# Handing the front over to attention: first key blocks loaded early, result stored by an accumulating DMA, semaphores cleared earlier

## The edit

The large tile that attention uses for keys, values and probabilities, the ring of query tiles and three small masks now exist from the beginning of the program, and the front keeps its input and some temporaries in that tile. Keys are laid out by block, so that a block covers two chunks of front input that are no longer needed; the front fills them with ones and issues the loads of blocks 0 and 1 in its seventh and eighth rounds. The front no longer waits for its own last stores; attention waits for them before it loads its constants, in its third unit. VectorE waits for the constants only before the first norm of the routing. The front writes x1 into the output, and the final stage adds its result there by an accumulating DMA from GpSimd's queue; the load of x1, the addition on GpSimd and the store from SyncE go. Semaphores of attention and experts are cleared by GpSimd inside the final stage, those of the front later in attention. In the front, one buffer goes (its value is written in place), and ScalarE applies the first norm after the gate's tanh instead of before it.

```diff
+def load_block(sp, q, raw, ring, qk_d, v_d, ahead):
+    loaded = (ahead["load_a"], ahead["load_b"])[q % 2]
+    cols = slice(q * CHUNK, (q + 1) * CHUNK)
+    qk = qk_d.rearrange("s q p n -> s (q p) n")
+    for parts, row in ((Q_PARTS, 0), (K_PARTS, D)):
+        dst = keys_of(raw, q).rearrange("p (a n) -> p a n", a=PAIRS) if row else queries_of(ring, q)
+        for b in range(2):
+            for r, part in enumerate(parts):
+                rows = slice(b * ROW_TILE + r * HD, b * ROW_TILE + (r + 1) * HD)
+                src = qk[part, row:row + D, cols].rearrange("(a b d) n -> b d a n", b=2, d=HD)[b]
+                sp.dma_start(dst[rows], src).then_inc(loaded, 16)
+    at = slice(q * TPC, (q + 1) * TPC)
+    sp.dma_start(values_of(raw)[:, at], v_d[:, at]).then_inc(loaded, 16)
...
 # front, SyncE
-            pipeline((x1_out, -2), (qk_out, -3), (u2_out, -2), (v_store, -3))
-            for n in ("x1_st", "u2_st", "v_st", "qk_st"):
-                sp.wait_ge(s[n], 16 * CHUNKS)
+            def first_blocks(c, b):
+                if c < 2:
+                    sp.wait_ge(ahead["ones"], c + 1)
+                    sp.wait_ge(s["qk_st"], 16 * (c + 1))
+                    sp.wait_ge(s["v_st"], 16 * (c + 1))
+                    load_block(sp, c, raw, ring, qk_d, v_d, ahead)
+
+            pipeline((x1_out, -2), (qk_out, -3), (u2_out, -2), (v_store, -3), (first_blocks, -6))
...
 # front, GpSimd
+            for q in range(2):
+                pool.wait_ge(s["x1"], TPC * 2 * (q + 1))
+                pool.memset(keys_of(raw, q).bitcast(F32), TWO_ONES).then_inc(ahead["ones"], 1)
...
 # front, ScalarE
-                    act.activation(r[:, t], z[:, t], ACT.Identity, bias=sm[:, 4, t:t + 1],
+                    act.activation(z[:, t], z[:, t], ACT.Identity, bias=sm[:, 4, t:t + 1],
...
-                     (normed, -1), (high(1), -2), (apply0, 3), (setup, 2), (high(2), -2), (tanh_gate(0), 0), (tanh_cand, 0))
+                     (normed, -1), (high(1), -2), (setup, 2), (tanh_gate(0), 0), (apply0, 3), (high(2), -2), (tanh_cand, 0))
...
 # attention, SyncE
-            load(0)
-            load(1)
-            for dst, src in consts:
-                sp.dma_start(dst, src).then_inc(s["consts"], 16)
             for u, (q, g) in enumerate(UNIT_ORDER):
                 send_shift(u)
+                if u == 2:
+                    for n in ("x1_st", "u2_st", "v_st", "qk_st"):
+                        pause(sp, ahead[n], 16 * CHUNKS, s["landed"])
+                    for dst, src in consts:
+                        sp.dma_start(dst, src).then_inc(s["consts"], 16)
...
 # attention, GpSimd
-            for x in spent.sems:
-                pool.sem_clear(x)
...
-            split_wo()
-            load_slab(0)
             for u, (q, g) in enumerate(UNIT_ORDER):
+                if u == SPLIT_WO:
+                    pool.wait_ge(s["landed"], 4)
+                    for x in spent.sems:
+                        pool.sem_clear(x)
+                    split_wo()
+                    load_slab(0)
...
 # attention, VectorE
             dve.memset(past[:, :], 0.0).then_inc(s["none"], 1)
-            dve.wait_ge(s["none"], 1)
-            dve.wait_ge(s["consts"], CONSTS)
-            dve.wait_ge(s["setup"], SETUP)
...
 # final stage, SyncE
-                ge(sp, loaded[c % 2], 16 * (c // 2))
-                sp.dma_start(tiles_of(x1, c), rows_of(x1_d, c)).then_inc(loaded[c % 2], 16)
-
-            def store(c, b):
-                sp.wait_ge(s["res"], c + 1)
-                sp.dma_start(rows_of(out, c), tiles_of(x1, c)).then_inc(s["sent"], 16)
-            chunks((store, 0))
-            sp.wait_ge(s["sent"], 16 * CHUNKS)
...
 # final stage, GpSimd
+            for x in done.sems:
+                pool.sem_clear(x)
+
             def result(c, b):
                 pool.wait_ge(s["r"], TPC * c + TPC)
-                pool.tensor_tensor(tiles_of(x1, c), tiles_of(ya, c), tiles_of(x1, c), ALU.add)\
-                    .then_inc(s["res"], 1)
+                pool.dma_start(rows_of(out, c), tiles_of(ya, c), accum_op=ALU.add).then_inc(queued["results"], 16)
             chunks((result, 0))
+            pool.wait_ge(queued["results"], 16 * CHUNKS)
```

More of the change, by code:

```diff
@@ L98, in slab_of, with keys_of, values_of, queries_of @@
     return W[k][:, :, e * n:(e + 1) * n, :]
-def front_phase(nc, root, queued, ident, x_in, gate_w, gate_b, cand_w, cand_b, log_decay, out_wT, out_b, norm_w, w_qkv,
+K_PARTS = (0, 0, 1)
+Q_PARTS = (0, 1, 0)
+ROWS = HD * len(K_PARTS)
+ROW_TILE = 64
+PAIRS = HEADS // 2
+ONE = 16384.0
+TWO_ONES = struct.unpack("f", struct.pack("2e", ONE, ONE))[0]
+LOADS = 2 * 2 * len(K_PARTS) + 1
+def keys_of(raw, q):
+    n = PAIRS * CHUNK
+    return raw[:, q * n:(q + 1) * n]
+def values_of(raw):
+    rest = raw[:, raw.shape[1] // 2:].bitcast(F32)
+    return rest[:, 0:TILES * HEADS * (HD + 1)].rearrange("p (t h d) -> p t h d", t=TILES, h=HEADS)
+def queries_of(ring, q):
+    return ring[:, 0 if q == 0 else 1 + q % 2]
+def load_block(sp, q, raw, ring, qk_d, v_d, ahead):
[11 more added lines that the diff above has]
+    sp.dma_start(values_of(raw)[:, at], v_d[:, at]).then_inc(loaded, 16)
+def front_phase(nc, root, queued, ident, eyes, raw, ring, ahead, x_in, gate_w, gate_b, cand_w, cand_b, log_decay, out_wT, out_b, norm_w, w_qkv,
                 x1_d, u2_d, qk_d, v_d):
@@ L110, in front_phase @@
         m = Memory(nc, ctx, "f", root)
-        X = m.sb("X", [P, TILES, D])
-        us = m.sb("us", [P, TILES, D])
-        uT = m.sb("uT", [P, DH, S + 2 * PAD])
+        flat = raw[:, :].bitcast(F32)
+        rest = flat.shape[1] // 2
+        X = flat[:, 0:TILES * D].rearrange("p (t d) -> p t d", d=D)
+        us = flat[:, TILES * D:2 * TILES * D].rearrange("p (t d) -> p t d", d=D)
+        ends = [rest + 2 * TPC * HEADS * (HD + 1)]
+        for n in (2 * DH * CHUNK, 2 * DH * CHUNK, DH * CHUNK, DH * D, D):
+            ends.append(ends[-1] + n)
+        tanh_g, tanh_c, gated, wout, junk = (flat[:, a:b] for a, b in zip(ends, ends[1:]))
+        tanh_g, tanh_c = (v.rearrange("p (b h n) -> p b h n", b=2, h=DH) for v in (tanh_g, tanh_c))
+        gated, wout = (v.rearrange("p (h n) -> p h n", h=DH) for v in (gated, wout))
+        uT = flat[:, flat.shape[1] - DH * (S + 2 * PAD):flat.shape[1]].rearrange("p (h n) -> p h n", h=DH)
+        diag = m.sb("diag", [P, DH, TAPS, P])
+        wqkv = m.sb("wqkv", [P, DH, 3 * D])
+        x1 = m.sb("x1", [P, TPC, D])
+        u2 = m.sb("u2", [P, TPC, D])
+        vt = m.sb("vt", [P, TPC, HEADS, HD + 1])
         st0 = m.sb("st0", [P, 2, TPC, 6])
@@ L119, in front_phase @@
         decay = m.sb("decay", [P, 2, DH])
-        diag = m.sb("diag", [P, DH, TAPS, P])
-        wout = m.sb("wout", [P, DH, D])
-        wqkv = m.sb("wqkv", [P, DH, 3 * D])
         ob = m.sb("ob", [OB_PARTS, D])
@@ L127, in front_phase @@
         norm = m.sb("norm", [P, D])
-        tanh_g = m.sb("tanh_g", [P, 2, DH, CHUNK])
         cand = m.sb("cand", [P, DH, CHUNK])
-        tanh_c = m.sb("tanh_c", [P, 2, DH, CHUNK])
-        gated = m.sb("gated", [P, DH, CHUNK])
         hT = m.sb("hT", [P, 2, DH, CHUNK])
         y = m.sb("y", [P, TPC, D])
-        junk = m.sb("junk", [P, D])
         ssq = m.sb("ssq", [P, TPC])
         z = m.sb("z", [P, TPC, D])
-        r = m.sb("r", [P, TPC, D])
-        x1 = m.sb("x1", [P, TPC, D])
-        u2 = m.sb("u2", [P, TPC, D])
         st = m.sb("st", [P, 2, TPC, 6])
@@ L143, in front_phase @@
         u2T = m.sb("u2T", [P, DH, CHUNK])
-        parts = m.sb("parts", [P, 2, 4, CHUNK], F16)
-        vt = m.sb("vt", [P, TPC, HEADS, HD + 1])
+        parts = ring[:, 1].rearrange("p (k q) n -> p k q n", k=2)
         G = [m.ps(f"G{h}") for h in range(DH)]
@@ L153, in front_phase @@
             "ut_done gate_conv tap tanh_g tanh_c gated scan proj y ssq z stz mvz a1 sdz a2 r x1 stx mvx "
-            "a3 sdx a4 u2 tr2 u2T qk v hi low vt x1_st u2_st qk_st v_st").split()}
+            "a3 sdx a4 u2 tr2 u2T qk v hi low vt blank").split()}
+        s.update({n: ahead[n] for n in ("x1_st", "u2_st", "qk_st", "v_st")})
         x_loaded = (s["x_even"], s["x_odd"])
@@ L218, in _ @@
             pool.memset(vt[:, :, :, HD:HD + 1], 1.0).then_inc(s["vt"], 1)
+            identb, ident16, mask_q = eyes
+            for x in eyes:
+                pool.memset(x[:, :], 0.0).then_inc(s["blank"], 1)
+            pool.wait_ge(s["blank"], len(eyes))
+            for eye in (identb, ident16):
+                pool.affine_select(out=eye[:, :], in_=eye[:, :], compare_op=ALU.not_equal, fill=1.0, base=0,
+                                   pattern=[[-1, P]], channel_multiplier=1).then_inc(ahead["eyes"], 1)
+            pool.affine_select(out=mask_q[:, :], in_=mask_q[:, :], compare_op=ALU.is_ge, fill=MASKED, base=0,
+                               pattern=[[-1, P]], channel_multiplier=1).then_inc(ahead["eyes"], 1)
+            for q in range(2):
+                pool.wait_ge(s["x1"], TPC * 2 * (q + 1))
```

(111 more changed lines are left out.)

## What the kernel has to compute

```python
# layer 0 (front): x1 = x + LN(RMSNorm(x_n + scan(gate * cand) @ out_w.T + out_b)),  x_n = LN(x)
gate = sigmoid(depthwise_conv(x_n, gate_w, gate_b)); cand = tanh(depthwise_conv(x_n, cand_w, cand_b))
h = associative_scan(gate * cand, decay=exp(log_decay))
# layer 1: out = x1 + LN(moe_block(u2)),  u2 = LN(x1)
q, k, v = heads(u2 @ w_qkv)                          # 16 heads of 16
o = softmax(causal(q @ k.T / sqrt(16))) @ v @ w_o
h = LN(u2 + o) * g1 + b1
w, e = top2(softmax(h @ wg))                         # weights sum to 1
moe = sum over the two experts of w * (gelu(h @ w1[e] + bb1[e]) @ w2[e] + bb2[e])
block = LN(h + moe) * g2 + b2
```

## Baseline

| | |
|---|---|
| time, median of 3 (lowest to highest) | 2478.77 us (2478.20 to 2481.13) |
| profiled execution, time / span | 2472.27 us / 2470.2 us |
| busy PE / DVE / ACT / POOL, share of the span | 86% / 76% / 61% / 25% |
| mean DMA rate | 79 GB/s |
| mean granted TensorE clock | 0.926 |

### Profiler output for the unedited kernel

The page is one execution under the profiler, slowest core; times in us unless marked ns, Lnnn a source line. Parts: engine busy times, 40 slices in busy tenths (PEclk is TensorE's granted clock), DMA queues, the critical chain, the costliest instruction groups (busy, mean ns, idle before and its releaser), DMA issues. The chain is left out here.

```text
span 2470.2 us, 50724 instructions
## 1 busy us (share of the span) xinstructions
PE 2129.9 (86%) x19205; PEld 954.7 (39%) x19206; DVE 1865.5 (76%) x2517; ACT 1501.6 (61%) x2105; POOL 625.6 (25%) x745
## 2 busy tenths in 40 slices
PE   7999569899999999999999999999784799999910
PEld 3445312222222222222222222222342689989810
DVE  7877257888889989999999999998775345445465
ACT  5655335676777777877778877778563333333344
POOL 1000121255443334333210000000144333333222
PEclk9999867998999999999999999999896899999965
DMA  3122533424424113311310000001356311111161
GB/s 96 60 82 91 132 72 57 105 86 138 117 82 129 64 64 81 87 64 65 59 70 13 30 17 30 30 25 49 106 162 221 121 47 51 47 47 51 36 223 62
DMA packets 104032, 195.80 MB, mean 79 GB/s; under 512 B 11905, under 2 KB 71812, under 8 KB 101664
## 3 DMA queue, kind: packets, MB, share of 16 engines
q1 hardware_dynamic: 79392, 99.50, 14.9%
q0 software_dynamic: 24448, 93.65, 11.0%
HBM read 91.35 MB, written 101.44 MB: 78 GB/s over the span
## 5 line engine op out<-in xcount | busy, mean ns | idle before, releaser
L1092 ACT ACTIVATE raw<-a_R 128x1024 f32<-128x1024 f32 (+3 forms) x1152 | 1089.7, 953 | 400.1 <-PE a_R L1347 373.2
L1155 DVE TENSOR_REDUCE a_mx<-a_R 128x2 f32<-128x1024 f32 (+1 forms) x1024 | 1188.2, 1204 | 146.5 <-PE a_R L1363 61.0
L1392 PE MATMUL a_O<-raw 128*17 128x256 f32 (+4 forms) x8960 | 698.1, 384 | 26.6 <-ACT raw L1092 17.5
L1363 PE MATMUL a_R<-raw,a_Q 48*128 48x512 f16 (+3 forms) x2304 | 438.4, 377 | 86.5 <-DVE a_mx L1155 24.8
L1347 PE MATMUL a_R<-a_Q,raw 49*128 49x512 f16 (+3 forms) x2304 | 439.6, 378 | 23.1 <-DVE a_mx L1155 16.3
L996 POOL TENSOR_SCALAR_AFFINE_SELECT raw<-raw 128x256 f32<-128x256 f32 x256 | 104.0, 406 | 1033.1 <-ACT raw L1092 1031.3
L1347 PEld LDWEIGHTS a_R<-a_Q,raw 49*128 49x128 f16 x2304 | 111.6, 93 | 494.4 <-issue 243.0
L1581 ACT ACTIVATE e_g<-e_H,k_tri 128x256 f32<-128x256 f32 x312 | 130.6, 470 | 264.5 <-PE e_H L1633 264.5
L1392 PEld LDWEIGHTS a_O<-raw 128*17 128x17 f32 x8960 | 152.2, 96 | 291.9 <-issue 228.5
L1363 PEld LDWEIGHTS a_R<-raw,a_Q 48*128 48x128 f16 x2304 | 112.0, 94 | 278.0 <-ACT raw L1092 160.8
L1633 PE MATMUL e_H<-e_xT,raw 128*128 128x256 f16 x1872 | 211.7, 273 | 0.0
(11 more groups left out here) (224 smaller groups left out, 1652.9 us busy)
## 6 DMA issues: line engine op xcount, KB each, us to landing
places_d<-k_h POOLq DMA_DIRECT2D x45, 780.0 KB, 6.3
k_h<-in_w POOLq DMA_DIRECT2D x16, 1024.0 KB, 6.4
wt_d<-a_parts POOLq DMA_DIRECT2D x16, 1024.0 KB, 4.4
raw<-wt_d SPq DMA_DIRECT2D x16, 1024.0 KB, 15.2
e_x<-places_d SPq DMA_DIRECT2D x39, 260.0 KB, 2.8
qk_d<-f_parts SPq DMA_DIRECT2D x8, 1024.0 KB, 4.5
a_Q<-qk_d SPq DMA_DIRECT2D x48, 128.0 KB, 5.0
raw<-qk_d SPq DMA_DIRECT2D x48, 128.0 KB, 9.3
```

The costliest lines, as they stand in the source:

```text
L1092: act.activation(Pt[:, n % P_SLOTS, :, c0:], R[:, 2 * slot:2 * slot + 2, c0:], ACT.Exp, scale=HD ** -0.5 / (QK_SCALE * QK_SCALE)).then_inc ...
L1155: dve.tensor_reduce(row.rearrange("p (b a t) -> p b a t", b=2, a=2)[:, :, pr, t], R[:, 2 * slot:2 * slot + 2, 0:width], AX.X, ALU.max).the ...
L1363: mm = pe.matmul(R[:, 2 * slot + b, at:at + width], queries(q)[rows, pair, t * P:(t + 1) * P], Kt[rows, pair, kk * CHUNK:kk * CHUNK + widt ...
L1392: mm = pe.matmul(O[h * VW:h * VW + HD + 1, cols], V[:, kk * TPC + j, g * GROUP + h, :], Pt[:, (2 * step + h // 2) % P_SLOTS, h % 2, cols], ...
```

## Timing with the edit

The edit saved 2.6% of the run time.

The changed kernel takes 2413.99 us (2410.16 to 2415.00), the kernel before 2479.14 us in the same comparison: ratio 0.9736, 95% interval 0.9722 to 0.9751, or 65 us faster. The profiled executions differ by less, 58.4 us of span (2470.2 to 2411.8), because the one of before is a quick one: 2472.27 us beside a median of 2479.14.

The account below looks back on a forecast made before the run. The prediction took the handover to be bound by transfers, not an engine, and summed 35 - 3 - 2 + 6 + 2 = 38 us, so 2441 us, 8 times in 10 between 2427 and 2457.

Parts of the forecast that it names:

- the idle handover between front and attention: Front to attention: early block loads and moved constants let VectorE start near 291 us, removing 35 us.
- 2 us for an earlier start: Final stage: VectorE busy 19.72 of 20 us, so dropping the x1 load only starts its first chunk earlier, 2 us.
- charged the front 3 us: Front: 26 added issues and two block loads share the queue with stores from single buffers, costing 3 us.
- The end of the program: Program's end: roughly 90 semaphore clears, 0.066 us each, move under VectorE's work, worth 6 us.
- the 2 us it was charged: Attention: constants, clears and splitting that now fall among its units cost 2 us.
- only as a risk: Front: loads, in-place value and ScalarE's order lose 4 us in each of 11 rounds, 44 us, giving 2485 us; slower 0.05.
- called even: Final stage: the last addition of 2.34 us goes, but an accumulating store reads as well as writes; no net gain.
- the better clock that the forecast held possible: Attention's first units: clock left as is; shorter TensorE idle may better it, covered by the range's low end.

Follow-up runs that it names:

- run 1: Not a label ("in this run, 1 us behind"); this run: changed kernel with blocks 0 and 1 loaded at attention's start, 2433.34 us, ratio to before 0.9826.
- one trace with the old order: Changed kernel with ScalarE in the front applying the first norm ahead of the gate's tanh again; 2421.62 us, ratio to the kernel before 0.9771.

## Looking back

### Why the prediction had the direction right and the size wrong

The kernel became 65 us faster; 38 us were forecast (2441 us, range 2427 to 2457). The main cause of the outcome was the one named, the idle handover between front and attention: 34.0 of the 58.4 us between the two traces. The forecast failed at two other terms. It gave the final stage 2 us for an earlier start, where VectorE's stalls behind GpSimd's additions were worth 13.8, and it charged the front 3 us, where the front got 5.2 us shorter. The end of the program gave 7.4 us instead of 6, attention with the experts lost the 2 us it was charged, and the remaining 6.6 of the 65 us are the difference between the two traces and the medians.

- **The handover, forecast 35 us, was 34.0.** VectorE's first maximum came 36.64 us behind the front's last store before and 2.60 us after. With the block loads alone moved back to attention's start, 17.1 us returned and the kernel took 2433.34 us instead of 2413.99. The rest is read from the traces and was not put back by itself; it went with the wait for the last stores and for the constants: before, VectorE started 14.4 us behind TensorE's first keys (311.69 to 326.09), in this run 1 us behind them.
- **Charging the front 3 us was the wrong sign.** It got 5.15 us shorter in the traces. The forecast priced the added loads and took ScalarE's new order (the first norm behind the gate's tanh instead of ahead of it) only as a risk. Without the early loads the front ended at 285.08 us instead of 284.30, so the loads cost nothing that shows. The order alone, in the kernel before, brought the front's end from 289.45 to 284.71 us and the time down by 11 us (ratio 0.9956): the gate's tanh frees the tile in PSUM, TensorE's result memory, that the next convolution writes, and TensorE's wait for it fell from 18.0 to 4.0 us, of which 9.6 us came back as other waits. The 11 us beside 4.7 us in the trace agree with the gap between the medians (65 us) and the profiled spans (58.4 us); one trace with the old order shows a lower clock in stretches where the new order was granted 1.00, but the other with the old order does not, so where the remaining 6 us come from stays open.
- **The final stage, forecast 2 us, gave 13.8: the step that failed most.** The forecast took VectorE, busy in 19.72 of 20 us, as the limit, so that only an earlier start of the first chunk could help. It read busy time as VectorE's own work, and looked at 2380 to 2400 us, ahead of GpSimd's first addition at 2403.99. From then on, seven of GpSimd's eight additions of 128x1024 each made a VectorE instruction stand still: 2.57 us instead of 0.48 at the first. From first load to last addition or store the final stage shrank from 89.21 to 75.40 us, and VectorE's busy time in it from 71.2 to 56.8 us with the same number of instructions. One unneeded addition per chunk, put into the changed kernel, brought 20.0 us of busy time and 18.8 us of time. The 2 us expected from dropping the load of x1 did not come: VectorE's first instruction stood 7.6 us behind the stage's first load before and 7.7 us after.
- The Trainium skill's "SBUF — State Buffer", section "Who interferes with whom", says that the ports of SBUF, the on-chip memory, which VectorE and GpSimd share are an exclusive lock: a VectorE instruction with two SBUF inputs contends with a GpSimd instruction that reads SBUF, while a VectorE instruction with at most one SBUF input, outside the two-port modes, does not. By that rule, the trace agrees: during one addition a two-input instruction of four elements per partition went from 0.16 to 2.12 us, and a reciprocal with one input kept its 0.18 us, though only in the addition's first 0.2 us.
- **The clears, forecast 6 us, were 5.9, in part by luck.** With them at the end again the tail grew from 11.1 to 17.0 us. But the forecast counted about 90 clears at 0.066 us; 79 moved, at 0.075 us. Addition and plain store against an accumulating store, called even, leave the remaining 1.4 of 7.4 us, and what gave it is open: from issue to landing the accumulating store takes 6.1 us, longer than a plain store of 2.9 us behind an addition of 2.34 us.
- **Attention with the experts, charged 2 us, lost 2.0** between VectorE's first maximum and the final stage's first load (2036.4 to 2038.4 us). In the six other traces, the one of before among them, this stretch lies between 2035.0 and 2041.0 us, so neither that charge nor the better clock that the forecast held possible can be read from it: the match is luck.

### What to carry to other kernels

Where the next stage's first blocks are complete long before the previous stage ends, issue their loads there, and move whatever else the next stage's first instruction waits for as well; here the loads were 17.1 of 34.0 us, the other waits the rest. An engine that is always busy may be stalled: compare the mean time of the same instruction in two stretches before calling it bound, and look at what GpSimd does where it is longer. In a pipelined stage, the order of pieces on an engine that is not the bottleneck decides when it frees the bottleneck's buffers.

### What was not expected of the hardware

GpSimd's addition stops VectorE's two-input instructions for nearly its whole length (2.1 us of 2.4 us); the one reciprocal that met an addition, at its start, kept its 0.18 us. Behind an accumulating store the same addition held VectorE for 3.1 to 3.3 us, longer than its own 2.87 us. An accumulating store of 512 KB to DRAM from GpSimd's queue lands in 6.1 us where a plain one from SyncE's takes 2.9 us; while it runs, VectorE's instructions keep their 0.48 us.
